# Attention in two passes: maxima from a first score pass enter the second as contraction rows, probabilities come out turned, values in f32

## The chip, the cores and the metric

The kernel runs on one core of a Trainium2 chip. The metric is the device time of one execution in microseconds. Before the change it is 1010.3 us (median of three executions, 1010.26 to 1015.66).

## What is computed

Eight layers act one after the other on x, four sequences of 256 tokens with 256 features, each as `x = x + layer(layernorm(x))`: an RWKV mixer, a top-1 mixture of eight experts, a Mamba-2 mixer, the same mixture again, attention A, a top-4 mixture of 32 experts, attention B, and that mixture again. The change touches the two attention layers. Attention A, cut to what matters:

```python
q = (x @ Wq).reshape(b, n, NUM_KV_GROUPS, GROUP_SIZE, HEAD_DIM)   # 4 groups of 4 heads, 16 wide
k = (x @ Wk).reshape(b, n, NUM_KV_GROUPS, HEAD_DIM)
v = (x @ Wv).reshape(b, n, NUM_KV_GROUPS, HEAD_DIM)
scores = jnp.einsum('bqgsd,bkgd->bgsqk', q, k) * scale
scores = jnp.where(causal, -jnp.inf, scores)
attn = jax.nn.softmax(scores, axis=-1)
ctx = jnp.einsum('bgsqk,bkgd->bqgsd', attn, v)
return ctx.reshape(b, n, D_OUT) @ Wo + bo
```

Attention B is the same with `slope * (key position - query position)` added to the scores (ALiBi) and the heads assigned to groups by `head % 4` instead of `head // 4`.

## The kernel before

Each engine has its own hand-written instruction order, and semaphores join them. The weights and x lie in SBUF throughout. A layer works on tiles of 128 tokens, two per sequence (`HALVES`), eight in all.

**Attention.** A score must be close to f32 though the matmuls are bf16: queries and keys are each taken apart into three bf16 parts (`take_apart`, L388 to 393; `split`), written to HBM and read back so that 16 features times six products of parts stand as 96 contraction rows (`Qs`, `Ks`, two buffers each; in layer B six more rows hold ALiBi). These transfers go on SyncE's queue, in `stack` (from L1812): parts of keys and queries out, then six reads for keys (L1830) and six for queries (L1833).

The main loop of `attention` runs over 64 heads (four sequences times 16). TensorE per head: `scores` (L700 to 703, queries on the partitions, one bank with 128 + 256 keys, each diagonal block with a mask added by a matmul with the identity), `turn` (L711, three f32 transposes of the exponentials), and `values` two heads behind (L729, fifteen small bf16/f16 matmuls: two f16 parts of the turned exponentials times three bf16 parts of the values, 16 wide plus a column of ones that gives the sum). VectorE per head: two maxima (`maxima`, L1424 and 1425), and the low f16 part (`low`, L1430). ScalarE per head: two exponentials with the maximum as bias (L1059, 1060) and the high f16 part (L1068). After 16 heads VectorE divides by the sums (`context`, L1442, 1445), reading the two banks (7 and 1) in which all heads of the sequence were gathered; `values` of the next sequence starts when both are read.

**Other work in the loop.** `between` places steps of other sequences at fixed heads: norm turned, keys, queries, values of the sequence two ahead (`NEXT`), context turned and projected for the sequence before (`LAST`). All of this uses bank 0. The first two sequences of a layer are prepared ahead of it, by `attention(layer, start=0)` and `start=1`: for A inside the mixture before it (behind its tiles 5 and 7), for B at the end of the MoE layer before it, steps in one row, all through bank 0. VectorE splits queries, keys and values of sequence 0, GpSimd those of the others. VectorE also carries, in layer B, the combination of the last four tiles of the MoE layer before it (`combine`, L1594, four operations a tile, fed by gathers of GpSimd), at heads 0, 1, 12 and 14 (`COMBINE`), and statistics and norms of the sequence two ahead at heads 3 and 7.

## Time and profile before

| | us |
|---|---|
| median of three executions | 1010.3 |
| the profiled execution | 1014.78 |
| its span, first to last instruction | 1013.0 |
| granted TensorE clock, mean | 0.835 |

| engine | busy us | share of the span |
|---|---|---|
| TensorE matmuls | 784.5 | 77% |
| TensorE weight loads | 581.7 | 57% |
| VectorE | 602.6 | 59% |
| ScalarE | 362.2 | 36% |
| GpSimd | 345.2 | 34% |

Busy shares are averages over stages with different limits. The attention stages lie at about 406 to 515 us and 703 to 819 us. A granted clock of 1.0 is 2.4 GHz and one of 0.5 is 1.2 GHz; values between are mixtures over time. A matmul's record is longer than the time it takes from the next one, since neighbours lie in the array together: costs are read from start to start. PE is TensorE, PEld its weight loads, DVE VectorE, ACT ScalarE, POOL GpSimd, SPq the issuing of transfers by SyncE.

### The profile page before, as it was taken

The page shows a single profiled execution, that of the slowest core. Times are in us where ns is not written, and L with a number is a line of the kernel's source. Part 1 is how long each engine was busy: PE and PEld are TensorE (multiplying, and loading weights), DVE is VectorE, ACT ScalarE, POOL GpSimd, SP SyncE. Part 2 cuts the span into 40 slices and gives each one's busy share as a digit, 9 for nine tenths or more (in the row PEclk, how much of TensorE's full clock was granted, in tenths as well). Part 3 has the DMA queues.
Part 4 walks back from the last instruction along what each step waited for, and adds up shares of the span by engine and source line. Part 5 has one row for each costly group of instructions (what it writes and reads, how often), then busy time and mean ns, then how long its engine had stood idle before and what let it go on. Part 6 is the DMA issues. An engine that isn't in the chain of part 4 may idle for free.

```text
span 1013.0 us, 18673 instructions
## 1 busy us (share of the span) xinstructions
PE 784.5 (77%) x5662; PEld 581.7 (57%) x5662; DVE 602.6 (59%) x1729; ACT 362.2 (36%) x1090; POOL 345.2 (34%) x484
## 2 busy tenths in 40 slices
PE   3478999988778988989865999827789864999900
PEld 2355446666555444878753887505678752887600
DVE  6994664866554545777856444343887856444332
ACT  2211002652212000767731554302667731554300
POOL 4311002044320012422006665276522006665264
PEclk9775997979887988889965999955889965999955
DMA  8000000000006504434001668736433001568843
GB/s 321 2 1 1 1 1 0 1 1 1 1 1 249 125 0 63 73 49 61 23 22 30 176 182 150 131 94 127 76 49 61 23 22 31 164 187 149 129 115 102
DMA packets 60074, 75.79 MB, mean 75 GB/s; under 512 B 8528, under 2 KB 52568, under 8 KB 59364
## 3 DMA queue, kind: packets, MB, share of 16 engines
q1 hardware_dynamic: 50768, 49.46, 18.7%
q0 software_dynamic: 9216, 25.18, 13.0%
q8 instruction: 51, 0.84, 0.4%
q14 instruction: 39, 0.32, 0.1%
HBM read 50.75 MB, written 23.86 MB: 74 GB/s over the span
## 4 chain that ended last, share of the span: by engine, by line
PE 53%; DVE 21%; DMA 8%; issue 7%; ACT 5%; POOL 4%; SPq 1%; DVEq 0%; POOLq 0%; ACTq 0%
PE bank L497 11%; PE bank L837 7%; DMA late<-normed_x,tok 5%; PE bank L850 4%; PE bank L820 3%; POOL early L1744 2%; PE bank L545 2%; PE bank L711 2%; PE bank L582 2%; PE bank L683 2%; DMA early<-grouped_y,slot 2%; PE bank L672 2%; PE bank L729 2%; ACT late L1068 2%; DVE early L1533 2%
## 5 line engine op out<-in xcount | busy, mean ns | idle before, releaser
L1731 POOL DMA_INDIRECT late<-normed_x,tok x128 | 121.4, 948 | 76.1 <-PE bank L820 68.4
L1629 POOL TENSOR_TENSOR rstd<-ve,neghalf 128x2 f32<-128x2 f32 (+1 forms) x27 | 20.6, 762 | 329.9 <-DVE ve L1159 329.8
L497 PE MATMUL bank<-early,xT 128*128 128x512 f32 x256 | 118.8, 618 | 0.0
L837 PE MATMUL bank<-arena,late 128*128 x512 | 112.6, 344 | 0.4
L1561 DVE TENSOR_TENSOR late<-late,bank 128x96 f32<-128x96 f32 x128 | 32.6, 254 | 125.0 <-ACT late L1118 125.0
L877 ACT ACTIVATE xT<-bank 128x256 f32<-128x256 f32 x64 | 24.5, 390 | 214.5 <-PE bank L434 214.1
L837 PEld LDWEIGHTS bank<-arena,late 128*128 128x128 f32 x512 | 82.5, 194 | 9.9 <-issue 7.8
L1430 DVE TENSOR_TENSOR late<-bank,late 128x384 f16<-128x384 f32 x128 | 71.2, 556 | 25.9 <-ACT late L1068 25.5
L1112 ACT ACTIVATE late<-bank 128x256 f32<-128x256 f32 x128 | 49.2, 384 | 103.4 <-PE bank L820 103.4
L497 PEld LDWEIGHTS bank<-early,xT 128*128 128x128 f32 x256 | 49.4, 198 | 60.2 <-issue 52.2
L711 PE MATMUL bank<-mats,late 128*128 128x128 f32 x384 | 71.7, 300 | 11.7 <-ACT late L1060 11.3
L729 PE MATMUL bank<-vt,late 128*128 128x17 bf16 x1920 | 68.5, 172 | 15.4 <-DVE late L1445 14.8
L729 PEld LDWEIGHTS bank<-vt,late 128*128 128x128 f16 x1920 | 68.2, 98 | 19.1 <-issue 16.1
L1744 POOL DMA_INDIRECT early<-grouped_y,slot x64 | 61.1, 955 | 46.4 <-DMA grouped_y<-late 27.9
L850 PE MATMUL bank<-arena,late 96*128 x256 | 76.7, 382 | 0.0
L434 PE MATMUL bank<-mats,xn 128*128 128x128 f32 x128 | 32.3, 365 | 55.7 <-DVE xn L1164 42.0
L1068 ACT ACTIVATE late<-bank 128x384 f16<-128x384 f32 x128 | 63.8, 498 | 24.0 <-PE bank L711 23.5
L820 PE MATMUL bank<-mats,late 128*128 128x128 f32 x256 | 52.7, 288 | 12.4 <-DMA late<-normed_x,tok 11.9
L1060 ACT ACTIVATE late<-bank,nmax 128x256 f32<-128x256 f32 x128 | 61.1, 477 | 0.0
L1594 DVE SCALAR_TENSOR_TENSOR X<-early,wts,X 128x256 f32<-128x256 f32 x64 | 32.0, 500 | 46.7 <-DMA early<-grouped_y,slot 45.1
L1289 DVE SCALAR_TENSOR_TENSOR acc<-bank,cmb,acc 128x256 f32<-128x256 f32 x96 | 41.6, 479 | 29.0 <-PE bank L497 28.8
L1566 DVE COPY late<-bank 128x256 f32<-128x256 f32 x128 | 54.4, 425 | 2.9 <-PE bank L850 1.4
(238 smaller groups left out, 1670.8 us busy)
## 6 DMA issues: line engine op xcount, KB each, us to landing
grouped_y<-late SPq DMA_DIRECT2D x128, 128.0 KB, 3.0
arena<-in_gu_w SPq DMA_DIRECT2D x1, 6144.0 KB, 19.1
early<-q_parts SPq DMA_DIRECT2D x48, 128.0 KB, 5.3
arena<-in_dn_w SPq DMA_DIRECT2D x1, 3072.0 KB, 32.5
q_parts<-late SPq DMA_DIRECT2D x16, 192.0 KB, 2.1
early<-in_f_w SPq DMA_DIRECT2D x1, 2048.0 KB
normed_x<-xn SPq DMA_DIRECT2D x16, 128.0 KB, 1.8
late<-normed_x,tok POOLq DMA_INDIRECT x128, 3.7
```

Source lines behind the costliest of these rows:

```text
L497: ins = mm(p[:, :], xcols(t)[:, c, :], f0_w[:, c, pair * 512:(pair + 1) * 512], start=(c == 0), stop=(c == DC - 1))
L711: ins = nc.tensor.transpose(p[:, c * P:(c + 1) * P], pexp[:, n % 3, c * P:(c + 1) * P], ident)
L729: ins = mm(bank[bk][:, lo:lo + VW], w[:, n % 3, c * P:(c + 1) * P], vt[:, seq % 3, l, h * NG + g, :], start=(k == 0), stop=(k == len(todo) ...
L820: ins = nc.tensor.transpose(bank[k][:, i * P:(i + 1) * P], xb[:, c % 4, i * P:(i + 1) * P], ident)
L837: ins = mm(bank[2 + k][:, 0:2 * FI], xbT[:, k, i, :], gu_w[:, i, bass.ds(e, 2 * FI)], start=(i == 0), stop=(i == DC - 1))
L850: mm(bank[6 + k][:, 0:D], hT[:, k, :], dn_w[:, bass.ds(e, D)], start=True, stop=True).then_inc(s["down"], 1)
L1060: nc.scalar.activation(pexp[:, n % 3, P:3 * P], p[:, P:3 * P], ACT.Exp, bias=nmax[:, n % 4, 1:2]).then_inc(as_["exp"], 1)
L1068: nc.scalar.activation(p_hi[:, n % 3, :], filled_bank(("turn", n))[:, 0:3 * P], ACT.Copy).then_inc(as_["hi"], 1)
L1430: V.tensor_tensor(p_lo[:, n % 3, :], filled_bank(("turn", n))[:, 0:3 * P], p_hi[:, n % 3, :], ALU.subtract).then_inc(as_["lo"], 1)
L1566: V.tensor_copy(yb[:, c % NXB, :], bank[6 + k][:, 0:D]).then_inc(s["yb"], 1)
L1731: G.indirect_dma_start(out=xb[:, j % NXB, :], out_offset=None, in_=xn_d[:], in_offset=bass.IndirectOffsetOnAxis(ap=tok[:, j:j + 1], axis=0 ...
L1744: G.indirect_dma_start(out=yg[:, i % NYG, :], out_offset=None, in_=yg_d[:], in_offset=bass.IndirectOffsetOnAxis(ap=slot[:, i:i + 1], axis= ...
```

## The change

The softmax goes over each group of four heads in two score passes.

*First pass* (`peak`): queries on the partitions as before, four heads in three banks (1, 2 in turn); the mask is laid down over the whole bank by one broadcast matmul of 512 columns. VectorE takes the negated maxima, splits them into two bf16 parts (`nm_b`), TensorE turns these (`turn_peaks`, eight partitions), ScalarE copies them to SBUF and issues two small transfers from its own queue that write them as two further contraction rows of `Qs` (opposite rows of ones in `Ks`).

*Second pass* (`score`): keys on the partitions, queries as moving columns of two or four heads at a time, so that the maxima are already subtracted and the exponentials come out turned, f32, with no transpose (banks 3, 4 in turn). *Values*: one f32 matmul takes two heads (512 columns), with 32 stationary columns (16 features, 16 of ones); its output stands in one of four strips of 32 partitions of bank 6 or 7, two groups to a bank. ScalarE empties a bank (`unload`), TensorE turns it back (`turn_out`, four transposes), VectorE divides (`context`, now by pairs of groups). The rows of `Wo` are permuted on the host to fit. Splitting of values and the f16 parts are gone.

*Order.* The first scores run two groups ahead and are interleaved with the second scores bank by bank. Steps of `between` sit at groups 1 to 3 and alternate over two banks (0 and 5; 0 and 1 in the calls with `start`). Half of the query split of sequences 2 and 3 moves from GpSimd to VectorE. `COMBINE` takes two tiles at each of groups 0 and 3.

The core of the diff:

```diff
+        P1_BANKS, P2_BANKS, WORK_BANKS = (1, 2), (3, 4), (0, 5)
+        FILLS = 3
-        COMBINE = {0: 4, 1: 5, 12: 6, 14: 7}
+        COMBINE = {0: (4, 5), 3: (6, 7)}
...
+                def turn_peaks(i):
+                    n = r * GROUPS + i
+                    pe.wait_ge(as_["nparts"], n + 1)
+                    bk = next(work_banks)
+                    p = claim(pe, bk, ("nmT", n), (as_["nmT"], n + 1))
...
+                def values(i):
...
+                    pe.wait_ge(as_["exp"], FILLS * n + 3)
+                    to = [p[(2 * (g % 2) + x) * VW:(2 * (g % 2) + x + 1) * VW, :] for x in range(2)]
+                    for x in range(2):
+                        mm(to[x], vt[:, seq % 3, g, :], pT0[:, n % 2, 2 * x:2 * x + 2, :], start=True, stop=False)
+                    for x in range(2):
+                        ins = mm(to[x].rearrange("p (i q) -> p i q", q=T)[:, :, P:T], vt[:, seq % 3, NG + g, :],
+                                 pT1[:, n % 2, 2 * x:2 * x + 2, :], start=False, stop=True)
...
-                scores(0)
-                scores(1)
-                for j in range(B * HEADS):
-                    if j + 2 < B * HEADS:
-                        scores(j + 2)
-                    turn(j)
-                    if j >= 2:
-                        values(j - 2)
-                    between(j // HEADS, j % HEADS, work)
+                for f in range(FILLS):
+                    peak(0, f)
+                turn_peaks(0)
+                for f in range(FILLS):
+                    peak(1, f)
+                for i in range(GROUPS):
+                    if i + 1 < GROUPS:
+                        turn_peaks(i + 1)
+                    for f in range(FILLS):
+                        if i + 2 < GROUPS:
+                            peak(i + 2, f)
+                        score(i, f)
+                    if i >= 1:
+                        values(i - 1)
+                    between(i // NG, i % NG, work)
...
+                    for l in range(MAXROWS):
+                        nc.scalar.dma_start(together(layer, Qs[seq % 2], g, 0, NS)[row + l:row + l + 1],
+                                            nmT[l * NS:(l + 1) * NS, n % 2, :]).then_inc(nm_in[n % 2], 16)
...
                 for i in range(GROUPS):
                     b, g = i // NG, i % NG
+                    if b + AHEAD_SEQ < B and g == 1:
+                        ln_norm(layer, pair(b + AHEAD_SEQ))
+                    if i + 2 < GROUPS:
+                        maxima(i + 2)
+                    if layer == ATTB and i in COMBINE:
+                        for t in COMBINE[i]:
+                            combine(MOE1, t)
+                    between(b, g, work)
+                    if b + AHEAD_SEQ < B and g == 0:
+                        ln_stats(layer, pair(b + AHEAD_SEQ))
+                    if b + AHEAD_SEQ < B and g == 3:
+                        split_queries(dve, V, steps, r * B + b + AHEAD_SEQ, 1)
```

TensorE, one head in the middle of stage A before the change: scores into one bank, three transposes, fifteen value matmuls of an earlier head, and the scores of the next.

```order
L700 MATMUL bank3<-early 128x128
L701 MATMUL bank3<-mask_b,ident_b 128x128
L702 MATMUL bank3<-early 128x256
L703 MATMUL bank3<-mask_b,ident_b 128x128
L711 MATMUL bank5<-mats,late 128x128 x3
L729 MATMUL bank7<-vt,late 128x17 x5
L729 MATMUL bank1<-vt,late 128x17 x10
L700 MATMUL bank4<-early 128x128
```

TensorE after the change, the end of group 2 of stage A (`early` holds `Qs` and `Ks`, `late` the exponentials; line numbers are those of the changed kernel): first scores of group 4 (L717, L720) and second scores of group 2 (L742 to 749), the values of group 1, then keys and queries of sequence 2.

```order
L717 MATMUL bank2<-mask_b,ident_b 128x512
L720 MATMUL bank2<-early 128x256 x2
L742 MATMUL bank4<-early 128x512
L744 MATMUL bank4<-ident_b,mask_b 128x2x128
L717 MATMUL bank1<-mask_b,ident_b 128x512
L720 MATMUL bank1<-early 128x256 x2
L747 MATMUL bank3<-early 128x512
L749 MATMUL bank3<-ident_b,mask_b 128x512
L765 MATMUL bank6<-late,vt 32x512 x2
L767 MATMUL bank6<-late,vt 32x2x128 x2
L668 MATMUL bank0<-xT,at_k 64x256 x2
L680 MATMUL bank5<-xT,at_q 128x256 x2
```

Transposes and small value matmuls are gone; wide bf16 matmuls and four f32 matmuls on strips of 32 partitions stand in their place.

ScalarE in the middle of stage A, before: exponentials and the high part of each head.

```order
L1059 ACTIVATE late<-bank3,nmax 128x128
L1060 ACTIVATE late<-bank3,nmax 128x256
L1068 ACTIVATE late<-bank6 128x384
L1059 ACTIVATE late<-bank4,nmax 128x128
L1060 ACTIVATE late<-bank4,nmax 128x256
L1068 ACTIVATE late<-bank5 128x384
```

ScalarE after, around groups 3 and 4 of stage A: `nmT` holds the turned maxima, the DMA rows write them into `Qs`.

```order
L1103 ACTIVATE nmT<-bank5 8x256
L1108 DMA early<-nmT 1x4x256 x2
L1118 ACTIVATE late<-bank4 128x512
L1118 ACTIVATE late<-bank3 128x512
L1118 ACTIVATE late<-bank4 128x512
L1082 ACTIVATE vt<-bank5 128x8x16
L1103 ACTIVATE nmT<-bank0 8x256
L1108 DMA early<-nmT 1x4x256 x2
```

Each group now has two transfers issued ahead of its exponentials, and three exponentials of 512 columns.

TensorE in a call with `start`, before: everything passes through bank 0.

```order
L434 MATMUL bank0<-mats,xn 128x128 x4
L660 MATMUL bank0<-xT,at_k 64x256 x2
L672 MATMUL bank0<-xT,at_q 128x256 x4
L667 MATMUL bank0<-at_v,xT 128x64 x4
```

The same call after:

```order
L441 MATMUL bank0<-mats,xn 128x128 x2
L441 MATMUL bank1<-mats,xn 128x128 x2
L668 MATMUL bank0<-xT,at_k 64x256 x2
L680 MATMUL bank1<-xT,at_q 128x256 x2
L680 MATMUL bank0<-xT,at_q 128x256 x2
L675 MATMUL bank1<-at_v,xT 128x64 x4
```

The steps alternate over two banks.

## Rows read from the trace of the kernel before

**Rows 1.** Table of stretches: busy us (instructions) of each engine, clock, DMA share, GB/s
```profile
405.00:515.00 110.00, 98.09 (x1521) 86.40 (x1520) 83.86 (x243) 77.04 (x217) 24.45 (x48) 0.89 0.29 48
704.00:820.00 116.00, 97.98 (x1515) 86.13 (x1513) 92.15 (x261) 77.89 (x219) 31.38 (x52) 0.88 0.30 51
```

**Rows 2.** Time line of TensorE, one head in stage A: start, length (both us), instruction
```profile
481.90 0.22 PE L700 MATMUL bank<-early 96*128 96x128 bf16 x1
...
482.02 0.27 PE L702 MATMUL bank<-early 96*128 96x256 bf16 x1
482.13 0.22 PE L703 MATMUL bank<-mask_b,ident_b 128*128 128x128 bf16 x1
482.20 0.52 PE L711 MATMUL bank<-mats,late 128*128 128x128 f32 x3
482.56 0.53 PE L729 MATMUL bank<-vt,late 128*128 128x17 bf16 x15
482.94 0.22 PE L700 MATMUL bank<-early 96*128 96x128 bf16 x1
```

**Rows 3.** Chain of waits into stage A: start, length, what
```profile
398.63 0.45 SPq L1833
...
399.12 7.00 DMA early<-q_parts
...
406.17 0.29 PE bank L700
```

**Rows 4.** Chain of waits at the end of stage A
```profile
507.11 0.48 ACT late L1060
...
514.94 0.42 DVE X L1416
```

**Rows 5.** Groups of stage A (405 to 515): busy us, mean ns, idle before, releaser
```profile
L729 PE MATMUL bank<-vt,late 128*128 128x17 bf16 x960 | 34.1, 171 | 7.7 <-DVE late L1445 7.4 <-DVE late L1430 0.2
...
L1425 DVE TENSOR_REDUCE nmax<-bank 128x1 f32<-128x256 f32 x64 | 26.6, 415 | 0.0
...
L1424 DVE TENSOR_REDUCE nmax<-bank 128x1 f32<-128x128 f32 x64 | 18.2, 284 | 12.9 <-PE bank L703 12.9
```

**Rows 6.** Time line of the mixture before stage A: weight loads, f32 passes of 512
```profile
366.33 0.19 PEld L497 LDWEIGHTS bank<-early,xT 128*128 128x128 f32 x1 [0.24 <-issue]
366.76 0.19 PEld L497 LDWEIGHTS bank<-early,xT 128*128 128x128 f32 x1 [0.24 <-issue]
```

**Rows 7.** Time line of stage A: keys and queries, and the head behind each
```profile
450.79 1.08 PE L660 MATMUL bank<-xT,at_k 128*64 128x256 f32 x4
...
451.80 0.23 PE L700 MATMUL bank<-early 96*128 96x128 bf16 x1
...
452.81 1.11 PE L672 MATMUL bank<-xT,at_q 128*128 128x256 f32 x4
...
453.76 0.22 PE L700 MATMUL bank<-early 96*128 96x128 bf16 x1
```

**Rows 8.** Groups of the whole span: the Mamba layer's exponentials of 512
```profile
L997 ACT ACTIVATE arena<-bank 128x512 f32<-128x512 f32 x16 | 9.4, 597 | 13.3 <-PE bank L582 11.9 <-DVE arena L1374 1.4
```

**Rows 9.** DMA issues on the page: KB each, median us to landing
```profile
early<-q_parts SPq DMA_DIRECT2D x48, 128.0 KB, 5.3
q_parts<-late SPq DMA_DIRECT2D x16, 192.0 KB, 2.1
```

**Rows 10.** Time line into stage B and its last addition
```profile
690.90 0.69 PE L434 MATMUL bank<-mats,xn 128*128 128x128 f32 x2 [2.45 <-DVE xn L1164]
...
702.64 0.31 PE L700 MATMUL bank<-early 102*128 102x128 bf16 x1
...
818.99 0.42 DVE L1416 TENSOR_TENSOR X<-bank,X 128x256 f32<-128x256 f32 x1 [0.55 <-PE bank L683]
```

**Rows 11.** Time line of the first call ahead of stage A
```profile
372.13 2.07 PE L672 MATMUL bank<-xT,at_q 128*128 128x256 f32 x4 [0.47 <-ACT late L1033]
...
377.23 1.97 PE L667 MATMUL bank<-at_v,xT 128*128 128x64 f32 x8 [0.47 <-ACT late L1044]
```

More of the change, by code:

```diff
@@ L330, in build, with heads_of, together, peak_row @@
         y_in = [sem(f"y_in{k}") for k in range(NYG)]
-        NEXT = {8: ("turn_x", 0), 9: ("turn_x", 1), 10: ("keys", 0), 11: ("queries", 0), 12: ("queries", 1), 13: ("values", 0)}
-        LAST = {3: ("turn_ctx", 0), 4: ("project", 0), 5: ("turn_ctx", 1), 6: ("project", 1)}
+        P1_BANKS, P2_BANKS, WORK_BANKS = (1, 2), (3, 4), (0, 5)
+        FILLS = 3
+        NEXT = {1: (("turn_x", 0), ("turn_x", 1)), 2: (("keys", 0), ("queries", 0), ("queries", 1)), 3: (("values", 0),)}
+        START_ORDER = tuple(x for g in sorted(NEXT) for x in NEXT[g])
+        LAST = {1: (("turn_out", 1),), 2: (("turn_ctx", 0), ("turn_ctx", 1)), 3: (("project", 0), ("project", 1))}
+        TURN_EARLY = {1: (0, 1), 2: (2,), 3: (3,)}
+        def heads_of(layer, g):
+            return [NS * g + i if layer == ATTA else NG * i + g for i in range(NS)]
+        def together(layer, tile, g, lo, hi):
+            r = "p (g i) t -> p g i t" if layer == ATTA else "p (i g) t -> p g i t"
+            return tile.rearrange(r, g=NG)[:, g, lo:hi, :]
+        def peak_row(layer):
+            return QROWS + (AROWS if layer == ATTB else 0)
         def pair(b):
@@ L393, in take_apart, with split_keys @@
             return eng.tensor_tensor(parts[2], rest, parts[1], ALU.subtract)
[L395 to L397 removed]
+        def split_keys(queue, eng, steps, seq):
             queue.wait_ge(as_["k"], seq + 1)
@@ new lines, in peak @@
+                    ins.then_inc(full[bk], 1)
+                def turn_peaks(i):
+                    n = r * GROUPS + i
+                    pe.wait_ge(as_["nparts"], n + 1)
+                    bk = next(work_banks)
+                    p = claim(pe, bk, ("nmT", n), (as_["nmT"], n + 1))
+                    pb = p[0:MAXROWS * NS, 0:T // 2].bitcast(BF16)
+                    for h in range(HALVES):
+                        ins = nc.tensor.transpose(pb[:, h * P:(h + 1) * P], nm_b[:, n % 2, h, :], ident_b)
+                    ins.then_inc(full[bk], 1)
@@ L749, in attention @@
-                values(B * HEADS - 2)
-                values(B * HEADS - 1)
-                for name, h, bk in FINAL:
-                    work(name, B - 1, h, bk)
+                for f in range(FILLS):
[13 more added lines that the diff above has]
+                    between(i // NG, i % NG, work)
+                    if i // NG == B - 1 and moe_next(layer):
+                        for t in TURN_EARLY.get(i % NG, ()):
+                            ln_T(layer + 1, t, next(work_banks))
@@ L754, in moe1 @@
+                values(GROUPS - 1)
+                for name, h in FINAL:
+                    work(name, B - 1, h)
             def moe1(layer):
@@ L1070, in attention, with unload @@
+                def unload(b, h):
+                    seq = r * B + b
+                    k = HALVES * seq + h
+                    act.wait_ge(*filled(("av", NG * seq + 2 * h + 1)))
+                    if k >= 1:
+                        act.wait_ge(*filled(("out", k - 1)))
+                    nc.scalar.activation(cu, filled_bank(("av", NG * seq + 2 * h + 1))[:, :], ACT.Copy).then_inc(as_["cu"], 1)
                 if start is not None:
-                    for i in sorted(NEXT):
-                        work(NEXT[i][0], start, NEXT[i][1])
+                    for name, h in START_ORDER:
+                        work(name, start, h)
@@ L1073, in attention @@
                     return
[L1074 to L1083 removed]
+                peaks_turned(0)
@@ L1085, in moe1 @@
+                unload(B - 1, 1)
+                for name, h in FINAL:
+                    work(name, B - 1, h)
             def moe1(layer):
@@ L1448, in attention @@
                 if start is not None:
-                    split(dve, V, steps, r, start)
+                    split_keys(dve, V, steps, r * B + start)
+                    for c in range(DC):
+                        split_queries(dve, V, steps, r * B + start, c)
                     return
@@ L1701, in attention @@
                     if start >= 1:
-                        split(pool, G, steps, r, start)
+                        split_keys(pool, G, steps, r * B + start)
+                        for c in range(DC):
+                            split_queries(pool, G, steps, r * B + start, c)
                     for h in range(HALVES):
@@ L1914 @@
     later = np.where(j > i, f(-1e30), f(0))
-    arrays["mask"] = later
+    arrays["mask"] = np.concatenate([0 * later, later], axis=1)
     def parts(v):
```

417 lines of the change are left out of this document (224 added, 193 removed).

## Prediction

> **What bounds it now.** I looked first at the table of stretches for the two attention stages [rows 1]. In 405 to 515 us TensorE is busy 98.1 of 110 us, VectorE 83.9, ScalarE 77.0, and TensorE's granted clock is 0.89; in 704 to 820 it is 98.0 of 116 at 0.88. Then I looked at one head in the time line of TensorE [rows 2]: its four score matmuls start at 481.90, its three transposes at 482.20, its fifteen value matmuls at 482.56, the next head at 482.94. So TensorE needs 0.30 + 0.36 + 0.38 = 1.04 us for a head: 4.16 for four, 66.6 for the 64 of a stage. The stage A runs from 406.17 [rows 3] to 514.94 + 0.42 = 515.36 [rows 4], 109.2 us. Work that both kernels share (norms turned, keys, queries, values, projections) is put at 17.5 us below. The other 109.2 - 66.6 - 17.5 = 25.1 us are waits and half clock; one piece is seen in the grouped lines: 7.4 us in which the value matmuls wait for the division of the batch before [rows 5], since a batch gathers in two banks that must be emptied first.
>
> TensorE is thus where a change of this stage is read, as long as the others keep below it.
>
> **Prices.** 256 columns of bf16 take 482.13 - 482.02 = 0.11 us [rows 2], so 512 take 0.22. An f32 matmul is recorded as two passes, and passes of 512 columns load their weights 0.43 us apart (366.33, 366.76) [rows 6]. A transpose of 128 takes 0.36 / 3 = 0.12.
>
> **The new work of one group (four heads), part by part.**
> - First scores: three banks, each a mask of 512 columns and 512 columns of scores: 6 x 0.22 = 1.32 us.
> - Second scores: 3 x 512, and masks of 256, 256 and 512 columns: 5 x 0.22 = 1.10.
> - Values, in f32: two matmuls of 512 and two of 256 columns, two passes each: 4 x 0.43 + 4 x 0.215 = 2.58. This replaces 4 x 0.38 = 1.52.
> - Transposes: the three of each head go (4 x 0.36 = 1.44); eight per batch come for the outputs (8 x 0.12 / 4 = 0.24) and two short ones for the maxima (0.11).
> - A matmul on a narrower strip of the array precedes full ones twice per group. The nearest row is the keys, 64 columns wide: 4 passes x 0.215 from 450.79 end at 451.65, the next head starts at 451.80, 0.15 later; behind the full-width queries the gap is 453.76 - (452.81 + 0.86) = 0.09 [rows 7]. So a change costs between 0.06 and 0.15; I take 0.1, or 0.2 a group.
>
> The sum is 5.55 us a group against 4.16: 16 x 1.39 = +22.2 us a stage. The shared work is the same instructions: per batch and look-ahead 4 x 0.12 + 12 x 0.215 + 8 x 0.12 = 4.0 (two batches), per output 4 x 0.12 + 8 x 0.215 = 2.2 (four), 1.0 for the next stage's turns: about 17.5. So TensorE alone has 88.8 + 17.5 = 106.3 us.
>
> **What else fits beside it.** VectorE: a maximum over 128 takes 0.284 and over 256 0.415 us [rows 5]; the slope gives 0.68 for a bank of 512, 2.04 a group, with two tiny operations about 2.5. ScalarE: an exponential of 512 elements took 0.597 [rows 8], so 1.8 for three exponentials, 0.4 for the turned maxima, and two DMA issues. An issue on SP takes 0.45 [rows 3]; ScalarE's queue has no issue in this trace, so from 0.05 (only a hand-over) to 0.45; I take the row: 0.9. In all 3.1 plus 0.3 for emptying value banks, below 5.55 too. Behind the issues stand the three exponentials, and behind them the second scores (two banks): score 2 needs exponential 0, about 2.2 us into the group, when TensorE is there as well. The transfer itself: 2.1 us is the nearest quiet landing, 5.3 that of the stacks [rows 9]. From the turned maxima to landed rows it is 0.3 + 0.35 + 0.45 + 2.1 = 3.2 (or 6.4) us; a group gives 5.55 + 0.6. So it hides when quiet and just not when the stacks run.
>
> **Waits of the new stage.** (1) The fill. Nothing covers the first round. Group 0's first scores at half clock take 2 x 1.32 = 2.6 us, the last maximum and the split about 1.2, the turn 0.4: 4.2. Copy, issues and landing (0.35 + 0.9 + 2.1) end at 7.6. Meanwhile TensorE does group 1's first scores to 6.8, but its queue has the second turn, which waits for their maxima to 8.0, and one more bank of first scores ahead of the second scores. So the first second-score comes about 8.8 us in, with 2 x 1.32 + 0.3 = 2.9 of useful work done: 5.9 lost, and 1.5 more in the next group, which has no values to cover its maxima. (2) VectorE works through statistics and norms of the next batch (about 1.6 late in front of group 3's maxima) and through half of the query split that moves from GpSimd to it (1.2 late, twice): 4. (3) The end: from the last values through copy, turn, division, turn, copy, project about 2.9 us idle; before, it was 507.11 to 515.36, much the same [rows 4]. With 1 us of half clock the stage loses 15.3: 106.3 + 15.3 = 121.6 instead of 109.2, +12.4. The old 7.4 us are gone in this, since four groups alternate between two banks. In stage B the four tiles of the pending MoE sum (four operations each) stay on VectorE, now two tiles at a time; it was 702.64 to 818.99 + 0.42 [rows 10], 116.8 us, 7.6 longer than A, and I leave that excess as it is: again +12.4.
>
> **Ahead of the stages.** Start work used one bank, so each step waited for ScalarE's copy: 0.47 us ahead of the first queries and of the values [rows 11], so with the second queries and the second turn about 2.0 us a call, and alternate banks remove it. In stage A one call lies ahead of the last tile of MOE0B and so of the splits and the stacks (7.00 us from the last issue at 399.08, ending at 406.12 [rows 3]): -2.0, and one more SP issue +0.45: -1.5. In B TensorE reaches the scores last, at 702.64; the second call waits 2.45 us for a norm [rows 10] behind the value split that goes (its 1.2 us, plus one gap ahead of it), and saves its own 2.0; the stacks, with two more issues in front, then become what is needed last: -2.2, an estimate between 0 and -4. The memset, the mask and the doubled weight layout are outside the path.
>
> **Sum.** 2 x 12.4 - 1.5 - 2.2 = +21 us. The profiled execution took 1014.8 (span 1013.0), so it would be 1036; it lies 4.5 above the median of 1010.3, so I give 1010.3 + 21 = **1031**.
>
> **The rivals.**
> - *The value matmuls overlap.* The two outputs of a pair go to disjoint 32-partition strips. If the second output's first pass runs beside the first output's second, and so on down the pairs, the six units of 0.43 us in a group become four: 2.58 to 1.72, so 0.86 x 32 groups = 27.5 less: 1004. For it: the operands share nothing. Against it: in this trace every pass waits out the columns of the one before, but all write the same strip, so no row tests it. This is not slower than before, and it decides from three quarters of this overlap on (21 of 27.5 us).
> The Trainium skill, TensorE: Matmul & The Clock Gate, section Part 3 (packing small matmuls), states that outputs placed at partitions 32j land in different column groups and run together, three of them 2.38 times as fast. By that rule it would be 1004; no run here shows it.
> - *The maxima's transfer lies on the path.* If it lands as the stacks do, in 5.3, turn to landing is 6.4 against 6.15 us, and with ScalarE late by a copy more in groups without other work: 0.5 to 1 us in about half of the groups, +8 to +16, and 3 in each fill: 1031 + 14 = 1045 at the middle. Against it: four rows of 512 B are small.
> - *The waits are not there.* If a strip change costs 0.06 instead of 0.1 (64 of them: 2.6 less), VectorE's lateness is absorbed (2 x 4 less) and each fill is 3 shorter, because issues cost 0.05 and the clock is full: 16.6 less: 1014.
> - Both the first and the third: 987.
>
> **Chances.** Forecast 0.40, its own range 1022 to 1041 (bounds of strip change, issue price and half clock, 3 us each). Overlap 0.36 (range 993 to 1013). Transfer 0.08. No waits 0.10. Both 0.06. About 1% (10 us) is what a measurement of this kernel can tell from no change. Faster by over 1%, below 1000.2: 0.06 + 0.14 of the overlap case: 0.20. Within: 0.22 + 0.09: 0.31. Slower: 0.40 + 0.08 + 0.01: 0.49. The range reaches from the bottom of the overlap's case to the top of the forecast's, 993 to 1041; it leaves out the lowest case, most of the transfer's and what the cases' own ranges miss, under 0.2 in all.
>
> **What would show it.** Second value matmul's start: 0.86 us behind the first (serial) or 0.43 (overlap). A quiet group's length: 5.5 or 4.7 us. First scores to first second-score: 8.8 us. Waits of the second scores for a DMA: none past the second group. Stage A: 121 us, stage B 129; first scores 1.5 and 2.2 us earlier. If ScalarE or VectorE were over 5 us a group, or the clock under 0.9 in mid-stage, the sum is wrong in its base.

## The result, and the profile after

The changed kernel takes 1043.7 us (median of four runs, 1040.2 to 1047.8) against 1011.0 for the kernel before on the same chip: 1.032 times the time, 95% interval 1.029 to 1.036. Forecast were 1031 us and a range of 993 to 1041; the direction was right, the time lies outside the range. The profiled execution takes 1041.1, its span is 1039.3.

The page of the changed kernel, busy time of each engine:

```profile
PE 785.5 (76%) x3774; PEld 500.5 (48%) x3774; DVE 544.8 (52%) x1513; ACT 298.1 (29%) x850; POOL 326.8 (31%) x443
```

TensorE is busy as long as before (784.5 us), VectorE 58 and ScalarE 64 us less. The change relieves two engines that did not set the time. Table of stretches for the two stages, to be set beside [rows 1]:

```profile
394.00:525.00 131.00, 108.29 (x576) 51.52 (x577) 57.22 (x141) 45.20 (x97) 14.28 (x25) 0.87 0.25 39
708.00:846.00 138.00, 109.68 (x578) 51.86 (x576) 65.45 (x157) 46.46 (x99) 21.34 (x31) 0.87 0.26 45
```

Stage A now goes from 394.09 to 524.75 and stage B from 707.87 to 845.57. Taken apart: "waits" are gaps of more than 0.25 us in TensorE's records of the stage, "half clock" is the rest of the stage times one minus the granted clock in it (what that work loses against 2.4 GHz), "work" is what is left, smaller gaps in it.

| us | stage A | work | waits | half clock | stage B | work | waits | half clock |
|---|---|---|---|---|---|---|---|---|
| before | 109.2 | 87.9 | 10.9 | 10.4 | 116.8 | 87.4 | 16.8 | 12.6 |
| forecast | 121.6 | 106.3 | 14.3 | 1 | 129.2 | | | |
| after | 130.7 | 94.0 | 22.3 | 14.4 | 137.7 | 94.2 | 27.8 | 15.7 |

The whole difference of the two spans, 26.3 us, is then: first scores of A 12.1 earlier, A 21.5 longer, the stretch between the stages 4.2 shorter (187.3 to 183.1), B 20.9 longer, the rest the same. Of the 12.1 us, 4.8 lie ahead of the first call for stage A, in code that the change doesn't touch, where the granted clock was 0.90 instead of 0.87. Without them the kernels differ by 31, which agrees with the medians.

**A group in mid-stage.** Time line of TensorE in the changed kernel, one group in the middle of stage A:

```profile
467.30 0.39 PE L712 MATMUL bank<-mask_b,ident_b 128*128 128x512 bf16 x1
467.52 0.39 PE L715 MATMUL bank<-early 96*128 96x128 bf16 x4
467.75 0.38 PE L742 MATMUL bank<-early 98*128 98x512 bf16 x1
467.97 0.27 PE L744 MATMUL bank<-ident_b,mask_b 128*128 128x256 bf16 x1
...
470.25 0.39 PE L747 MATMUL bank<-early 98*128 98x512 bf16 x1 [0.80 <-ACT late L1118]
470.47 0.38 PE L749 MATMUL bank<-ident_b,mask_b 128*128 128x512 bf16 x1
470.78 1.05 PE L765 MATMUL bank<-late,vt 128*32 128x512 f32 x4
471.67 0.60 PE L767 MATMUL bank<-late,vt 128*32 128x256 f32 x4
472.20 0.66 PE L688 MATMUL bank<-mats,late 128*128 128x128 f32 x4
472.78 0.28 PE L730 MATMUL bank<-ident_b,nm_b 128*8 128x128 bf16 x2
476.72 0.61 PE L712 MATMUL bank<-mask_b,ident_b 128*128 128x512 bf16 x1 [3.66 <-DMA early<-q_parts]
```

Three things are to be seen. The bf16 scores cost what was forecast: 0.22 and 0.11 us from start to start. The value matmuls take 472.20 - 470.78 = 1.42 us where the forecast has 2.58 and a strip change, 2.68: they overlap, as an experiment below shows. The group, from 467.30 to 472.20 without its wait, costs 4.10 us; by the forecast's prices and the measured values it would be 1.32 + 1.10 + 1.42 = 3.84. Of the difference 0.09 is the step onto the strip: from the last mask to the first value matmul it is 470.78 - 470.47 = 0.31 where 512 columns take 0.22, and the forecast priced only the step off it. The other 0.17 is the tail of the record ahead of the wait. And there are waits that the forecast has nowhere: 0.80 us for ScalarE's exponential ahead of the third bank of second scores, 3.66 us for the stacks of the next sequence.

**Why the third bank waits.** Time line of ScalarE in another group of stage A, and TensorE's rows for the first and the third bank of second scores:

```profile
424.89 0.36 ACT L1103 ACTIVATE nmT<-bank 8x256 bf16<-8x256 bf16 x1
425.28 1.20 ACTq L1108 DMA_DIRECT2D early<-nmT  x2
426.57 1.08 ACT L1118 ACTIVATE late<-bank 128x512 f32<-128x512 f32 x2 [1.33 <-issue]
```

```profile
424.69 0.38 PE L742 MATMUL bank<-early 98*128 98x512 bf16 x1
424.90 0.27 PE L744 MATMUL bank<-ident_b,mask_b 128*128 128x256 bf16 x1
...
427.23 0.39 PE L747 MATMUL bank<-early 98*128 98x512 bf16 x1 [0.85 <-ACT late L1118]
```

An issue on ScalarE takes 0.58 us (the line shows two with the gap between them, 1.20), not 0.45. The first second-score was in its bank at 424.90 + 0.27 = 425.17, but its exponential starts at 426.57 behind copy and issues, and TensorE, with two banks for second scores, waits for it. Over stage A these waits are the grouped line of L747:

```profile
L712 PE MATMUL bank<-mask_b,ident_b 128*128 128x512 bf16 x16 | 7.4, 460 | 11.1 <-DMA early<-q_parts 11.1
L747 PE MATMUL bank<-early 98*128 98x512 bf16 x16 | 7.2, 448 | 7.1 <-ACT late L1118 7.1
```

(L712 is the first scores of a group: 5.35 us ahead of the stage, 2.11 at 444.61, 3.66 at 476.72.)

**Why the stacks come late.** SyncE's queue around sequence 3 in stage A, and the last operation on VectorE that it waits for:

```profile
457.37 6.85 SPq L1904 DMA_DIRECT2D q_parts<-late  x2
464.32 2.96 SPq L1916 DMA_DIRECT2D early<-k_parts  x6
467.32 3.01 SPq L1920 DMA_DIRECT2D early<-q_parts  x6
```

```profile
463.39 0.42 DVE L407 TENSOR_TENSOR late<-late 128x256 bf16<-128x256 f32 x1
```

GpSimd's half of the split is done and sent at 457.37. VectorE's half stands behind the division and two additions and ends at 463.81; only then can the twelve stack issues follow, the last of which lands at 476.67. First scores run two groups ahead of the second, so they want the stacks two groups sooner than second scores would.

### The profile page after: what moved, and what is told of

The parts are those of the page before. It is cut to its first block, busy times and chain, and to the rows that moved or that the text cites. A ratio compares the mean times of both kernels' runs of the same rounds, so it can differ in the third digit from the quotient of the medians.

```text
span 1039.3 us, 14163 instructions
## 1 busy us (share of the span) xinstructions
PE 785.5 (76%) x3774; PEld 500.5 (48%) x3774; DVE 544.8 (52%) x1513; ACT 298.1 (29%) x850; POOL 326.8 (31%) x443
## 4 chain that ended last, share of the span: by engine, by line
PE 51%; DVE 19%; DMA 12%; issue 5%; POOL 4%; SPq 4%; ACT 3%; ACTq 2%; DVEq 0%; POOLq 0%
PE bank L504 11%; PE bank L880 7%; DMA late<-normed_x,tok 5%; PE bank L893 4%; DMA early<-q_parts 4%; DMA early<-grouped_y,slot 3%; PE bank L863 3%; PE bank L765 2%; PE bank L552 2%; POOL early L1818 2%; PE bank L589 2%; SPq L1916 2%; ACTq L1108 2%; PE bank L698 2%; DVE early L1605 2%
## 5 line engine op out<-in xcount | busy, mean ns | idle before, releaser
L1700 POOL TENSOR_TENSOR rstd<-ve,neghalf 128x2 f32<-128x2 f32 (+1 forms) x27 | 20.6, 762 | 377.0 <-DVE ve L1225 376.9
L1818 POOL DMA_INDIRECT early<-grouped_y,slot x64 | 61.1, 955 | 46.4 <-DMA grouped_y<-late 27.8
L1118 ACT ACTIVATE late<-bank 128x512 f32<-128x512 f32 x96 | 54.6, 596 | 72.8 <-PE bank L744 34.5
L1494 DVE TENSOR_REDUCE nm<-bank 128x4 f32<-128x512 f32 x32 | 22.1, 690 | 82.3 <-PE bank L715 82.2
L863 PE MATMUL bank<-mats,late 128*128 128x128 f32 x256 | 52.5, 287 | 12.0 <-DMA late<-normed_x,tok 11.7
L1497 DVE TENSOR_REDUCE nm<-bank 128x2 f32<-128x512 f32 x64 | 44.2, 690 | 14.5 <-PE bank L720 12.6
L441 PEld LDWEIGHTS bank<-mats,xn 128*128 128x128 f32 x128 | 18.7, 182 | 68.6 <-DVE xn L1230 40.8
L863 PEld LDWEIGHTS bank<-mats,late 128*128 128x128 f32 x256 | 33.6, 144 | 34.3 <-DMA late<-normed_x,tok 24.2
L1184 ACT ACTIVATE late<-bank 128x96 f32<-128x96 f32 x128 | 32.1, 251 | 47.0 <-PE bank L880 47.0
```

The lines of the kernel that those rows point to most:

```text
L441: ins = nc.tensor.transpose(p[:, c * P:(c + 1) * P], xn[:, t, c * P:(c + 1) * P], ident)
L863: ins = nc.tensor.transpose(bank[k][:, i * P:(i + 1) * P], xb[:, c % 4, i * P:(i + 1) * P], ident)
L1118: nc.scalar.activation(to, filled_bank(("score", FILLS * n + f))[:, :].rearrange("p (x q) -> p x q", q=P if f == 2 else T), ACT.Exp).then_ ...
L1497: V.tensor_reduce(nm[:, n % 2, 1, 2 * f - 2:2 * f], p.rearrange("p (x k) -> p x k", k=T), AX_X, ALU.max, negate=True).then_inc(as_["nmax"], 1)
L1818: G.indirect_dma_start(out=yg[:, i % NYG, :], out_offset=None, in_=yg_d[:], in_offset=bass.IndirectOffsetOnAxis(ap=slot[:, i:i + 1], axis= ...
```

## Experiments

All times are given against the kernel before on the same chip; the changed kernel stands at 1.032.

### The start calls over two banks, alone

```diff
# the kernel before
+                start_banks = itertools.cycle(TPB)
...
+                    if start is not None:
+                        bk = next(start_banks)
                     if name == "turn_x":
-                        ln_T(layer, t, 0)
+                        ln_T(layer, t, bk)
...
-                        p = claim(pe, 0, ("k", seq), (as_["k"], seq + 1))
+                        p = claim(pe, bk, ("k", seq), (as_["k"], seq + 1))
```

> The kernel before with only one part of the change: the calls ahead of the stages alternate over banks 0 and 1. If a call is only shortened by the gaps in front of its steps (the prediction's -1.5 and -2.2), it comes out 3.7 us below the kernel before (ratio 0.996). If the gaps also held the clock down (the first call took 10.66 us before and 4.86 in the changed kernel, 3.3 of the difference being half clock by the granted clock of that stretch), each call ahead of stage A saves 4 to 6 us until the stacks become what stage A waits for: 7 in A and 4 in B, 11 in all, ratio 0.989.

1002.7 us, 0.993 (0.991 to 0.995): 7 us saved, more than the prediction's 3.7 and less than 11. The time line of TensorE in the first call, to be read against [rows 11]:

```profile
366.29 0.66 PE L435 MATMUL bank<-mats,xn 128*128 128x128 f32 x4
367.48 1.08 PE L665 MATMUL bank<-xT,at_k 128*64 128x256 f32 x4 [0.53 <-ACT xT L882]
368.48 1.99 PE L677 MATMUL bank<-xT,at_q 128*128 128x256 f32 x8
370.32 1.00 PE L672 MATMUL bank<-at_v,xT 128*128 128x64 f32 x8
371.15 7.09 PE L498 MATMUL bank<-early,xT 128*128 128x512 f32 x16
```

The call takes 371.15 - 366.29 = 4.86 us against 10.66 before. The gaps (one of 0.53 us here, five of about 0.5 before) explain 2 us of the difference. Most of the rest is the clock, which was granted at 0.62 over the call before and at 1.0 here: eight query passes take 1.84 us here, four took 2.07 in [rows 11], since the granted clock fell to 0.5 among the gaps. Stage A's first scores then wait 6.2 us for the stacks, so the second call's saving is mostly spent in that wait.

### The start calls of the changed kernel back in one bank

```diff
-                work_banks = itertools.cycle(TPB if start is not None else WORK_BANKS)
+                work_banks = itertools.cycle((0,) if start is not None else WORK_BANKS)
```

> The changed kernel with the calls ahead of the stages back in one bank, as before the change. In the kernel before, two banks alone gave -7 us. Theory that the effect belongs to the calls alone and not to the rest of the change: 7 us more, 1051 (stage A's first scores 6 to 8 us later, stage B's 1 to 4, where the stacks have two issues more in front). Rival, the calls hide behind the stacks in the changed kernel: under 3 us.

1053.5 us, 1.044 (1.040 to 1.048): 10 to 12 us more. Stages A and B nearly keep their lengths (131.9 and 138.8). So this part of the change is worth 7 us in the kernel before and 10 to 12 in this one, and the rest costs 40 to 44.

### Values ordered by output, and both outputs in one strip

```diff
                     for x in range(2):
                         mm(to[x], vt[:, seq % 3, g, :], pT0[:, n % 2, 2 * x:2 * x + 2, :], start=True, stop=False)
-                    for x in range(2):
                         ins = mm(to[x].rearrange("p (i q) -> p i q", q=T)[:, :, P:T], vt[:, seq % 3, NG + g, :],
```

> The changed kernel with its four value matmuls ordered by output strip: both matmuls of the first output, then both of the second. Neighbours then write the same strip, but for one pair in the middle. If matmuls of different strips run beside each other (the changed kernel's four take 1.42 us from first to behind last), they take about 2.58 minus one overlap of 256 columns, 2.2 to 2.6, and with 32 groups the kernel is 20 to 35 us slower than the changed one (1064 to 1079). If the short time has another reason (a faster second pass), the order doesn't matter and it stays at 1044.

1044.1 us, 1.035 (1.030 to 1.041): no difference. The time line of TensorE:

```profile
460.93 1.06 PE L765 MATMUL bank<-late,vt 128*32 128x512 f32 x4
461.82 0.61 PE L766 MATMUL bank<-late,vt 128*32 128x256 f32 x4
462.36 0.66 PE L688 MATMUL bank<-mats,late 128*128 128x128 f32 x4
```

In the program L765 and L766 now alternate, but the records show all four passes of L765 first: the second output's L765 starts 0.01 us behind the first's, ahead of the first output's L766. That fits two strips that each work off their own matmuls, and doesn't prove it. So the same kernel with one expression changed (both outputs then land in one place, so half of the context is missing):

```diff
-                    to = [p[(2 * (g % 2) + x) * VW:(2 * (g % 2) + x + 1) * VW, :] for x in range(2)]
+                    to = [p[2 * (g % 2) * VW:(2 * (g % 2) + 1) * VW, :] for x in range(2)]
```

> The kernel with values by output, with one expression changed: both outputs of a pair go to the same strip of 32 partitions (so half of the context is missing and the other half is that of the second output; every instruction and its size are as before). Theory that each strip works off its own matmuls and the two strips of a pair run beside each other whatever the order: with one strip the four matmuls of a group take 2.58 us instead of 1.42, TensorE's work grows by 1.16 x 16 = 18.6 us a stage, and the kernel comes out 25 to 37 us above 1044 (part of it fills waits). Rival, a stationary operand of 32 columns is simply faster: the four matmuls keep 1.42 us and the time 1044.

1070.2 us, 1.061 (1.058 to 1.064), 26 us more than with two strips. The time line:

```profile
482.41 1.04 PE L765 MATMUL bank<-late,vt 128*32 128x512 f32 x2
483.29 0.59 PE L766 MATMUL bank<-late,vt 128*32 128x256 f32 x2
483.72 1.02 PE L765 MATMUL bank<-late,vt 128*32 128x512 f32 x2
484.58 0.59 PE L766 MATMUL bank<-late,vt 128*32 128x256 f32 x2
485.11 0.66 PE L688 MATMUL bank<-mats,late 128*128 128x128 f32 x4
```

Now the order in time is that of the program and the four take 2.70 us up to the next full-width matmul: the forecast's 2.58 plus 0.12 for the strip change, for which it had 0.1. Work in stage A rises from 94.0 to 115.0 us. It is the strips that make the values cheap. The Trainium skill, TensorE: Matmul & The Clock Gate, Part 3 (packing small matmuls), has outputs at partitions 32j run together; by these two kernels the trace agrees, 1.42 against 2.70 us for a pair of outputs.

### Exponential ahead of the issues

```diff
-                    if i + 1 < GROUPS:
-                        peaks_turned(i + 1)
-                    exps(i)
+                    exps(i, (0,))
+                    if i + 1 < GROUPS:
+                        peaks_turned(i + 1)
+                    exps(i, (1, 2))
```

> The changed kernel with ScalarE's order turned in each group: the first exponential goes ahead of the copy of the turned maxima and the two DMA issues (0.37 + 2 x 0.58 = 1.5 us) instead of behind them. Theory that the third second-score bank waits for ScalarE's queue (11 waits of about 0.8 us a stage, two of 1.6): they go, 8 to 10 us a stage; the maxima's rows land 0.6 us later, hidden. Time 1044 - 14 to 18 = 1026 to 1030. Rival, the transfer is as close to the path as the exponential: what the third bank gains, the first second-score of the next group loses, 1044 within 3.

1030.5 us, 1.022 (1.017 to 1.027): 10 to 13 us less. Grouped lines of stage A:

```profile
L712 PE MATMUL bank<-mask_b,ident_b 128*128 128x512 bf16 x16 | 7.3, 457 | 14.0 <-DMA early<-q_parts 14.0
L747 PE MATMUL bank<-early 98*128 98x512 bf16 x16 | 6.7, 417 | 1.2 <-ACT late L1118 1.2
```

The waits for ScalarE fall from 7.1 to 1.2 us and those for the turned maxima's transfer don't grow; but the waits for the stacks grow from 11.1 to 14.0 (from 5.8 to 7.9 without the one ahead of the stage), since the groups ahead are quicker and the stacks no earlier.

### Query split back on GpSimd

```diff
-                    if b + AHEAD_SEQ < B and g == 3:
-                        split_queries(dve, V, steps, r * B + b + AHEAD_SEQ, 1)
...
-                    split_queries(pool, G, steps, r * B + b, 0)
+                    for c in range(DC):
+                        split_queries(pool, G, steps, r * B + b, c)
```

> The changed kernel with the second half of the query split of sequences 2 and 3 back on GpSimd, as before. Theory that the waits of first scores for the stacks (2.1 and 3.7 us in stage A, 0.7 and 3.2 in B) come from this half, which ends 4.8 and 6.6 us after GpSimd's half: GpSimd needs 2.3 us for it, so the stacks start 2.5 to 4 us earlier, the waits all but go, VectorE loses 1.2 us four times, and with the half clock behind each wait it is 8 to 14 us: 1030 to 1036. Rival, the release of the buffers by the exponentials of two sequences before is what holds the stacks: gain under 3 us.

1029.5 us, 1.020 (1.015 to 1.025): 12 to 14 us less; stage A is 121.6, B 129.5. SyncE's queue for sequence 3, and TensorE's first scores that need its stacks:

```profile
459.24 2.68 SPq L1903 DMA_DIRECT2D q_parts<-late  x2
462.02 2.85 SPq L1915 DMA_DIRECT2D early<-k_parts  x6
```

```profile
475.23 0.39 PE L712 MATMUL bank<-mask_b,ident_b 128*128 128x512 bf16 x1
```

The two transfers out are now issued within 2.68 us instead of 6.85, and the first scores wait for nothing. GpSimd is slower at this work (0.67 us for a subtraction that takes VectorE 0.43), but in the changed kernel it is busy for only 14 of stage A's 131 us.

### MoE sums and statistics ahead of stage B

```diff
-        COMBINE = {0: (4, 5), 3: (6, 7)}
+        COMBINE = {1: (6,), 2: (7,)}
...
+                if layer == ATTB:
+                    for t in (4, 5):
+                        combine(MOE1, t)
+                    ln_stats(layer, pair(AHEAD_SEQ))
                 maxima(0)
```

> The changed kernel with the sum of tiles 4 and 5 of the MoE layer, and the statistics of sequence 2, ahead of stage B's first maxima (VectorE idles there for 13 us), and tiles 6 and 7 at groups 1 and 2. Theory that the waits of 5.4 and 2.9 us of first scores for maxima in stage B come from two tiles' sums (4.4 and 5.0 us) in front of the maxima: both shrink to at most 1.5 each, with half clock behind them 6 to 9 us: 1035 to 1038. Rival, the sums wait for their gathers and only move the wait: 1044 within 3. Stage A stays as it is in both.

1038.7 us, 1.029 (1.026 to 1.032): 3 to 5 us less. The intervals overlap, so the kernel's time alone doesn't show the gain; the stage in the trace does. Stage B is 131.4 instead of 137.7, A 130.0 as before. In the changed kernel this was the largest wait of the stage (time line of TensorE, and VectorE's sums in front of the maximum it waits for):

```profile
729.71 0.61 PE L717 MATMUL bank<-mask_b,ident_b 128*128 128x512 bf16 x1 [5.42 <-DVE nm L1494]
```

```profile
721.78 4.41 DVE L1666 SCALAR_TENSOR_TENSOR X<-early,wts,X 128x256 f32<-128x256 f32 x8
```

### The three together

The edits of the last three experiments in one kernel.

> The changed kernel with three of the edits together: exponential ahead of the issues, split on GpSimd, MoE sums early. They touch different waits, so they should add up: 13 + 14 + 8 = 35 us from 1044, 1009, the kernel before within 3. If they share waits (the stacks' waits grew to 2.6 and 5.3 us when the exponential went ahead, as the groups before are faster), it is 1015 to 1020.

1013.5 us, 1.005 (1.001 to 1.008): 28 us less than the changed kernel, where the three alone add up to 26. They touch different waits. Stage A is 118.6 and B 117.7 (work 93.0 and 93.3, waits 14.1 and 15.4, half clock 11.5 and 9.0). Half clock went with the waits: 20.6 us of waits and 9.6 of half clock are gone from the two stages together. One wait has grown, and it is the second rival's. The chain of waits:

```profile
459.49 0.58 ACTq L1108
460.07 0.03 issue
460.10 4.85 DMA early<-nmT
464.95 0.05 issue
464.99 0.39 PE bank L742
```

A transfer of 2 KB lands 4.85 us after the start of its issue, while the twelve stack transfers run; by the semaphore's updates in the same trace it takes 1.6 us in a quiet group. TensorE waits 2.9 us for it in stage A and 2.6 in B, once in each.

### Idle matmuls ahead of the stage, and in every wait of the fill

`warm(k)` issues k matmuls of 512 columns with the identity into a bank that is free there.

```diff
+                warm(22)
                 for f in range(FILLS):
                     peak(0, f)
+                warm(5)
                 turn_peaks(0)
```

> The changed kernel with 22 idle matmuls (512 columns, result never read) on TensorE ahead of each stage's first scores, where it waits 5 us for the stacks, and 5 more in front of the first turned maxima. Theory that the half clock of the first 20 us of each stage follows the idle stretch ahead of it: the fill then runs at 2.4 GHz, first scores to first second-score takes 8.5 instead of 10.3 us, and the stage is 5 to 8 us shorter, 10 to 16 in all: 1028 to 1034. Rival, the fill's own waits bring the clock down all the same: under 4 us in all.

1039.3 us, 1.028 (1.024 to 1.032): 4 us less, not separable from the changed kernel. In stage A the clock of the fill began at 2.4 GHz and fell in its second filler stretch. Then with more of them:

```diff
+                warm(30)
                 for f in range(FILLS):
                     peak(0, f)
+                warm(6)
                 turn_peaks(0)
...
                 for i in range(GROUPS):
+                    if i == 0:
+                        warm(6)
...
+                        if i == 0 and f == 0:
+                            warm_later(4)
                         score(i, f)
```

> The changed kernel with idle matmuls of 512 columns in every wait of the fill: 30 ahead of the first scores (22 left a wait of 1.3 us), 6 ahead of each of the first two turned maxima, 4 ahead of the first second-score. With 22 and 5 the clock stayed at 1.0 until 403 us and fell in the second filler stretch. Theory that every wait of over 1 us is followed by half clock some us later: with the fill's waits covered the clock stays at 1.0 through the first 20 us and the half-clock loss of a stage falls from 14.4 to 7 to 9 us; the fillers themselves outlast their waits by about 2 us a stage, so the kernel is 8 to 12 below 1044. Rival, the clock falls in the fill although TensorE has no waits: half-clock loss stays over 12 us and the kernel is at 1044 or above.

1041.0 us, 1.033 (1.029 to 1.036): no difference. Table of stretches, the changed kernel first, this one second:

```profile
394.00:398.00 4.00, 2.86 (x11) 1.14 (x11) 2.33 (x5) 0.00 (x0) 0.74 (x2) 0.50 0.50 132
398.00:402.00 4.00, 3.16 (x13) 1.23 (x13) 2.13 (x4) 0.37 (x1) 0.00 (x0) 0.50 0.52 107
402.00:406.00 4.00, 2.91 (x13) 1.42 (x14) 1.05 (x4) 0.97 (x2) 0.00 (x0) 0.50 1.28 112
```

```profile
395.00:400.00 5.00, 4.65 (x27) 2.23 (x26) 1.16 (x2) 0.00 (x0) 2.75 (x5) 1.00 0.44 77
400.00:405.00 5.00, 4.66 (x29) 2.03 (x27) 3.48 (x9) 0.37 (x1) 0.00 (x0) 1.00 0.52 126
405.00:410.00 5.00, 3.68 (x23) 1.72 (x21) 1.77 (x3) 1.57 (x3) 0.00 (x0) 1.00 1.27 105
```

The first second-score of stage A in TensorE's time line, in the same order:

```profile
404.43 0.61 PE L742 MATMUL bank<-early 98*128 98x512 bf16 x1 [0.60 <-DMA early<-nmT]
```

```profile
407.88 0.39 PE L742 MATMUL bank<-early 98*128 98x512 bf16 x1 [1.32 <-DMA early<-nmT]
```

The half clock is gone from the fill (stage A's loss is 5.9 instead of 14.4 us, B's 8.8 instead of 15.7), and the kernel's time shows no gain. From their first scores on the stages are 2.6 and 4.1 us shorter (128.1 and 133.6), so 15.4 us less half clock is worth 6.7 in the profiled executions. The 30 fillers outlast the landing of the stacks by 0.7 and 1.1 us, and the untouched code ahead of the first call took 3.1 us longer in this execution; that hides most of it. From the first scores to the first second-score (394.09 and 398.20 are the starts of the first scores) it is 407.88 - 398.20 = 9.7 us instead of 404.43 - 394.09 = 10.3: the chain through VectorE's maxima, ScalarE's issue and the transfer sets the fill, and a quick TensorE waits where a slow one worked. Neither theory's time was right, though the first was right on the clock.

### Fillers in the two best forms

The three edits together, with the fillers just shown:

> The kernel with three edits mended, with idle matmuls in the waits of the fill as well. In the changed kernel the fillers took the half clock out of the fill and gave only about 2 us a stage, as VectorE's maxima and the transfer of the turned maxima bound the fill. If that holds here too, it is 2 to 5 us below 1013.5: 1009 to 1011, no better than the kernel before. If the half clock is what is left of the loss (11.5 and 9.0 us a stage), it is 1000 to 1004.

1012.0 us, 1.002 (0.9995 to 1.004): no better than the kernel before. From its first scores on stage A is 6.0 us shorter than without fillers (112.6, half clock 1.7) and B 4.8 longer (122.5), where second scores wait 7.0 us for the transfer of the maxima instead of 4.5. And the kernel before with its start calls over two banks, and fillers:

```diff
+                for _ in range(26 if layer == ATTA else 10):
+                    mm(bank[7][:, :].rearrange("p (x k) -> p x k", k=P), ident_b[:, :],
+                       mask_b[:, :].unsqueeze(1).to_broadcast([P, NS, P]), start=True, stop=True)
                 scores(0)
```

> The kernel before with two banks in the calls ahead of the stages, and idle matmuls (26 ahead of stage A, 10 ahead of B) where TensorE waits 6.2 and 2.7 us for the stacks. Its first 6 us of scores in each stage ran at 1.2 GHz. Theory that the clock counts there, as the old form has no transfer in its fill: 2 to 3 us a stage, 997 to 999. Rival, as in the changed kernel the fill is bound by the other engines: within 2 us of 1002.7.

1000.4 us, 0.990 (0.988 to 0.993). Against the same form without fillers (0.993, 0.991 to 0.995) the intervals overlap, so 2 us from the clock are likely but not shown. The form before with two banks in its start calls beats both kernels, with or without fillers.

## Why the prediction was wrong

By its own steps, first as sizes in stage A (121.6 forecast, 130.7 measured):

- **Values in series, 2.58 us a group: wrong.** The row quoted for it (passes 0.43 apart) was sound, but all of its neighbours wrote the full width. On two strips the pair takes 1.42 with the strip change, on one 2.70. That is 21.0 us of work in stage A, so the overlap rival (chance 0.36) was the true case, and larger than its price of 0.86 a group. As work it is some 42 us in the two stages; in the kernel's time the one-strip experiment shows 26, since the rest only takes the place of waits and half clock.
- **Other work: 8.7 us too small.** With one strip the work is 115.0 where the sum had 106.3. 3.8 of it lay already in the old form: 66.6 + 17.5 = 84.1 was priced where the trace of before holds 87.9. The other 4.9 us are of the size of two things seen above: the step onto a strip (0.09, up to two a group, up to 2.9 a stage), which the forecast left out, and the tail of a record ahead of each wait (0.17, with 27 waits instead of 10), which counts as work here. How they divide is open.
- **"With 1 us of half clock": wrong by 13.4 us.** As a size this is the step that fails worst. [rows 1] gave the granted clock as 0.89, and the kernel before loses 10.4 us by it in stage A. The forecast let all 25.1 us of waits and half clock go with the old form and put a list of waits and 1 us in their place. But the kernel with the fill's waits filled shows that the part in the fill is mostly hidden (8.5 us less half clock made stage A 2.6 shorter), and the three mends of waits took 9.6 us of half clock with them, so this term and the next are not independent.
- **Waits, 14.3 forecast, 22.3 measured.** By place: fill 3.0 (7.4 forecast), VectorE's lateness 0.9 (4), the end 1.9 (2.9), but the third bank of second scores 7.0 and the stacks 5.8 where the forecast has nothing, a norm 1.1, and smaller ones the rest. The fill shows fewer waits only because TensorE worked through it at half clock; it took 10.3 us for 8.8, as two issues take 0.58 instead of 0.45 each (the first of all 1.17) and the transfer, counted from the start of the second issue, 4.2 where the forecast has 2.1 behind it: the stacks of the next sequence were on their way at the same time. For the third bank, the prediction had the exponential "about 2.2 us into the group, when TensorE is there as well". TensorE is there 2.15 us after the group's first scores begin (470.25 - 0.80 - 467.30), as it said; but the bank is free when the exponential ends, 0.8 later. And "waits of the second scores for a DMA: none past the second group" all but held, while the *first* scores, two groups ahead, waited for the stacks. The split's move was priced as 1.2 us of VectorE, not as a delay of the twelve transfers behind it on SyncE's queue. Undone, it gives 12 to 14 us.

Overlap -21.0, other work +8.7, half clock +13.4, waits +8.0: +9.1, and 121.6 becomes 130.7. This divides the length; it doesn't say what each term alone is worth. The one-strip kernel helps there, as its values are in series like the forecast's. Its stage A takes 143.3 us against 121.6: 8.7 more work, 2.9 more waits (17.2) and 10.1 more half clock (11.1). So the clock is the largest miss in the forecast's own case too, and the two strips then took 12.6 us off the stage. What experiments tie to the kernel's time are the waits: with the three mended it is 28 us shorter.

- **Stage B "excess as it is": wrong.** Two tiles of MoE sums at a time in front of maxima made a wait of 5.4 us (group 3's) and a later one of 3.0; with the sums moved stage B is 6.3 us shorter. B came out 8.5 over its forecast.
- **Ahead of the stages -1.5 and -2.2: right in sign, too small.** The start calls were priced by their gaps alone. Two banks alone give 7 us, undone in the changed kernel 10 to 12, because the gaps had brought the clock down.
- **The base.** The sum in profiled terms was +21, measured +26.3, of which a quicker stretch ahead of both stages hides 4.8.
- **Rivals.** Overlap: true, but not sufficient, as waits and clock took more than it gave. The transfer on the path: 0.9 us of TensorE's waits in both stages together, fills included, and seen at 2.9 and 2.6 us once a stage when the three others are out of the way. Its sum was off as well: 8 to 16 and 3 in each of two fills make 14 to 22, so 1049 in the middle and not 1045. "The waits are not there": false. That the forecast's direction was right is owed to errors of both signs.

Confirmed as forecast: bf16 prices, the maximum over a bank (0.69 us for 0.68), the exponential (0.60), the change off a strip (0.12 for 0.1), VectorE and ScalarE below TensorE's load.

## What to carry to other kernels

Before an operation is priced from a row, ask what its neighbours shared in that row: matmuls that write different strips of 32 partitions ran side by side, and a row from full-width matmuls hid that. A piece moved between engines is to be priced at the queue that waits for it, not at the engine that does it, and a first pass that runs further ahead brings its inputs' due time forward by as much. Waits and half clock of the old form don't vanish with it: start from their measured sum, and take the clock as worth something only where TensorE itself is what ends last.

## What was not expected of the hardware

By their records matmuls of different strips start out of program order: with the program alternating L765 and L766, the second output's L765 started 0.01 us behind the first's and 0.88 us ahead of L766 of the first. Small gaps cost more than their length: six steps with five gaps of about 0.5 us took 10.66 us, with one such gap 4.86. A 2 KB transfer landed 1.6 us after the start of its issue in quiet groups, and up to 6.4 us after it beside the stacks. In stage A's fill with 22 fillers the clock fell among busy matmuls, about 2 us behind a wait of 1.3 us (the next five fillers took 2.1 us), and stayed at 2.4 GHz when that wait and the next were filled too. Fillers took 15.4 us of half clock out of the two stages, which shortened them by 6.7 us in the trace and the kernel by nothing that its time shows. And the same untouched code ahead of the attention stages took up to 5 us more or less from one profiled execution to the next, as the granted clock did.
